# Residual with tokens on partitions, gates multiplied into the output matrices

## The diff under test

The sum `x1` is computed with tokens on partitions. The out-projection takes `h` as the stationary operand and the output matrix as the moving one, so its result has tokens on partitions; the gate, now one number for each column, is multiplied into the output matrix for each sample by GpSimd (`gated_out`), and in the second loop into the matrix `c_wo` (`gated_wo`). The gates are computed as rows of 16 partitions, clamped by GpSimd, written to device memory, and read back one sample at a time, spread over all partitions. The copy `xres` with its loads, and the transposes of `x1`, go; x1 is kept in the place of the input rows. The biases become rows. The convolution, the attention, and the experts compute what they did; the PSUM banks are dealt out anew, and every engine's list has a new order. The experts' biases get a buffer of their own.

```diff
+GATE_LOADS = (0, 4, NS)
-XRES_LOADS = (0, 4, 8, NS)
...
+            def gate_rows_to_dram():
+                sp.wait_ge(ev["gate_rows_ok"], 1)
+                sp.dma_start(gates_d, gate_rows).then_inc(gate_rows_out, 16)
+
+            def gate_rows_of(b):
+
+                if b == 0:
+                    sp.wait_ge(gate_rows_out, 16)
+                wait(sp, ev["out_g_ok"], b - 1)
+                wait(sp, ev["bias2_ok"], b - 1)
+                sp.dma_start(gate_row_of[b % 2][:, :], gates_d[b:b + 1, :].broadcast_to([P, 2 * D])
+                             ).then_inc(gate_rows_back[b % 2], 16)
...
             for b in range(NS):
                 spread_taps(b)
                 if b == 0:
-                    load_xres(0)
+                    gate_rows_to_dram()
+                if b == 1:
+                    gate_rows_of(0)
+                if b >= 1:
+                    gate_rows_of(b)
                 if 1 <= b < 3:
                     load_x(b + 1)
-                if 2 <= b < 4:
-                    load_xres(b - 1)
...
             def residual_bias(b):
                 wait(pool, ev["x1_ok"], b)
-                if b in XRES_LOADS:
-                    pool.wait_ge(xres_in[XRES_LOADS.index(b)], 16)
-                xs = xres[:, b, :]
-                nc.gpsimd.tensor_tensor(xs, xs, gate_bias[:, 0, b:b + 1].broadcast_to([P, T]),
-                                        ALU.add).then_inc(ev["xb_ok"], 1)
+                wait(pool, ev["out_g_ok"], b + 1)
+                xs = x_rows(b)
+                nc.gpsimd.tensor_tensor(xs, xs, over_rows(out_g_of[b % 2][:, IC + 1, :]), ALU.add).then_inc(ev["xb_ok"], 1)
...
             def keep_residual(b):
                 wait(pool, ev["x1_ok"], b + 1)
-                nc.gpsimd.tensor_scalar(xres[:, b, :], x1[:, :], gate_bias[:, 1, b:b + 1], None,
-                                        ALU.add).then_inc(ev["x1_kept"], 1)
+                wait(pool, ev["bias2_ok"], b + 1)
+                nc.gpsimd.tensor_tensor(x_rows(b), x1[:, :, :], over_rows(bias2_of[b % 2]), ALU.add).then_inc(ev["x1_kept"], 1)
...
+            def gated_out(b):
+                pool.wait_ge(gate_rows_back[b % 2], 16 * (b // 2 + 1))
+                wait(pool, ev["out_g_ok"], b)
+                wait(pool, ev["out_mm"], b - 1)
...
+                gate = gate_row_of[b % 2][:, 0:D].unsqueeze(1).broadcast_to([P, IC + 2, D])
+                nc.gpsimd.tensor_tensor(out_g_of[b % 2], out_w[:, :, :], gate, ALU.mult).then_inc(ev["out_g_ok"], 1)
+
+            def gated_bias2(b):
...
+                nc.gpsimd.tensor_tensor(bias2_of[b % 2], bias2_row[:, :], gate_row_of[b % 2][:, D:2 * D],
+                                        ALU.mult).then_inc(ev["bias2_ok"], 1)
...
+            def gated_wo(b):
+                wait(pool, ev["v2w_mm"], b - 3)
+                if b in GATE_LOADS:
+                    pool.wait_ge(gates2_in[GATE_LOADS.index(b)], 16)
+                nc.gpsimd.tensor_tensor(wo_of[b % 4], part("c_wo"), gates2[:, b, :], ALU.mult).then_inc(ev["wo_ok"], 1)
...
             def project_out(b):
-                for c in range(IC):
-                    ins = mm(out_ps, out_t[:, c, :], h[:, c, :], c == 0, False)
+                wait(pe, ev["out_g_ok"], b + 1)
+                wait(pe, ev["x1_ok"], b)
+                for i in range(TT):
+                    for c in range(IC):
+                        ins = mm(out_ps[:, i, :], h[:, c, i * P:(i + 1) * P], out_g_of[b % 2][:, c, :], i == 0 and c == 0, False)
                 ins.then_inc(ev["outa_mm"], 1)
 
             def project_mlp(b):
                 wait(pe, ev["zsilu_ok"], b + 1)
-                mm(out_ps, out_m[:, :], z_silu2[:, :], False, True).then_inc(ev["out_mm"], 1)
-
-            def residual_to_tokens(b):
-                wait(pe, ev["x1_ok"], b + 1)
-                wait(pe, ev["p_ok"], b + 4)
                 for i in range(TT):
-                    ins = flip(x1_ps[:, i, :], x1[:, i * P:(i + 1) * P])
-                ins.then_inc(ev["x1_mm"], 1)
+                    ins = mm(out_ps[:, i, :], z_silu2[:, i * P:(i + 1) * P], out_g_of[b % 2][:, IC, :], False, i == TT - 1)
+                ins.then_inc(ev["out_mm"], 1)
...
             def residual(b):
                 wait(dve, ev["out_mm"], b + 1)
                 wait(dve, ev["xb_ok"], b + 1)
+                wait(dve, ev["n2_ok"], b)
                 wait(dve, ev["x1_kept"], b)
-                v.scalar_tensor_tensor(out=x1[:, :], in0=out_ps, scalar=mod[:, 2, b:b + 1], in1=xres[:, b, :],
-                                       op0=ALU.mult, op1=ALU.add).then_inc(ev["x1_ok"], 1)
+                v.tensor_tensor(x1[:, :, :], out_ps, x_rows(b), ALU.add).then_inc(ev["x1_ok"], 1)
...
             def outputs2(b):
                 wait(pe, ev["p2T_ok"], b + 1)
                 wait(pe, ev["xo_ok"], b)
-                for c in range(HC):
-                    ins = mm(y2_ps, v2w[:, c, :], p2_t[:, c, :], c == 0, c == HC - 1)
+                for i in range(TT):
+                    for c in range(HC):
+                        ins = mm(y2_ps[:, i, :], p2_t[:, c, i * P:(i + 1) * P], v2w[:, c, :], c == 0, c == HC - 1)
                 ins.then_inc(ev["y2_mm"], 1)
```

More of the change, by code:

```diff
@@ L158, in adaln_block_kernel @@
         z_bias = sb("z_bias", 2)
-        out_m = sb("out_m", D)
+        out_w = sb("out_w", IC + 2, D)
+        bias2_row = sb("bias2_row", D)
+        gate_row_of = [sb(f"gate_row_{i}", 2 * D) for i in range(2)]
         slot_q = sb("slot_q", S)
@@ L222, in adaln_block_kernel @@
         p2_of = [carve(TT, HS) for _ in range(2)]
+        wo_of = [carve(D) for _ in range(4)]
         mx2_of = [carve(HC, TT * HPC) for _ in range(2)]
@@ L367, in _ @@
                 load_experts(3 * (2 + i) + 2)
+            sp.wait_ge(ev["u_mm"], 1)
+            for i in range(2):
+                b = slice(GATE_LOADS[i], GATE_LOADS[i + 1])
+                rows = gates_d.rearrange("(o b) d -> o b d", o=1)[:, b, D:2 * D]
+                sp.dma_start(gates2[:, b, :], rows.broadcast_to([P, b.stop - b.start, D])).then_inc(gates2_in[i], 16)
             for t in range(NS):
                 sp.wait_ge(ev["xo_ok"], t + 1)
-                sp.dma_start(out[:, bass.ds(t, 1), :], xres[:, bass.ds(t, 1), :]).then_inc(stored, 16)
+                sp.dma_start(out[:, t, :, :], x_rows(t)).then_inc(stored, 16)
             sp.wait_ge(stored, 16 * NS)
@@ L434, in lead @@
                 row_root(2)
+                gate_rows_clamped()
+                out_copy()
                 row_root(3)
+                gated_out(0)
                 inner_root(0)
+                gated_bias2(0)
                 row_root(4)
+                gated_out(1)
+                residual_bias(0)
+                gated_bias2(1)
                 row_root(5)
-                residual_bias(0)
+                inner_root(1)
                 keep_residual(0)
+                row_root2(0)
+                gated_out(2)
@@ L451, in lead @@
-                keep_residual(2)
                 row_root2(2)
                 residual_bias(3)
+                gated_out(4)
+                keep_residual(2)
+                row_root(8)
+                inner_root(4)
                 residual_bias(4)
-                row_root(8)
+                gated_bias2(4)
+                row_root2(3)
+                keep_residual(3)
+                gated_out(5)
+                gated_out(6)
+                inner_root(5)
+                row_root(9)
@@ new lines, in lead @@
+                keep_residual(4)
+                row_root2(4)
+                residual_bias(5)
+                gated_bias2(5)
+                inner_root(6)
+                row_root(10)
+                gated_bias2(6)
+                residual_bias(6)
+                keep_residual(5)
+                row_root2(5)
+                gated_out(7)
+                gated_out(8)
+                inner_root(7)
+                row_root(11)
+                residual_bias(7)
+                row_root2(6)
@@ L457, in _ @@
+                keep_residual(6)
+                gated_bias2(7)
+                row_root(12)
+                inner_root(8)
+                row_root2(7)
+                gated_out(9)
+                residual_bias(8)
+                keep_residual(7)
+                inner_root(9)
+                row_root(13)
+                gated_bias2(8)
+                residual_bias(9)
+                row_root2(8)
+                keep_residual(8)
             pool.wait_ge(pool_ready, 1)
             lead()
-            for t in range(4, 15):
+            for t in range(9, 16):
@@ L480, in probs2 @@
                                         ALU.mult).then_inc(ev["p2_ok"], 1)
+            def gated_wo(b):
[3 more added lines that the diff above has]
+                nc.gpsimd.tensor_tensor(wo_of[b % 4], part("c_wo"), gates2[:, b, :], ALU.mult).then_inc(ev["wo_ok"], 1)
             def slot2(t):
+                if exists(t):
+                    gated_wo(t)
+                if exists(t + 1):
```

(200 more changed lines are left out.)

708 lines of the change are left out of this document (361 added, 347 removed).

## What the kernel has to compute

```python
mod = (_silu(L0_c) @ L0_wmod).reshape(L0_c.shape[0], 6, 1, -1)
sa, ca, ga, sb, cb, gb = (mod[:, 0], mod[:, 1], mod[:, 2], mod[:, 3], mod[:, 4], mod[:, 5])
ga = (2 * (ga >= 0) - 1) * jnp.maximum(jnp.abs(ga), 0.25)
gb = (2 * (gb >= 0) - 1) * jnp.maximum(jnp.abs(gb), 0.25)
h = _layernorm(x, axis=-1) * (1 + ca) + sa
x = x + ga * _L0_attn_ref(h, ...)   # in-projection, gated causal convolution, layer norm, MLP, out-projection
h = _layernorm(x, axis=-1) * (1 + cb) + sb
x = x + gb * _L0_ffn_ref(h, ...)    # slots attend to tokens, 16 experts work on the slots, tokens attend to slots
```

## Baseline

| what | before |
|---|---|
| median of 3 runs | 231.1 us (230.93 to 233.02) |
| the profiled execution | 231.82 us, its span 230.0 us |
| PE, PEld busy | 216.5, 171.5 us |
| DVE, ACT, POOL busy | 177.9, 129.9, 95.9 us |
| 20 to 40 us: matmuls, DVE busy, POOL busy, DMA share | 139, 14.62 us, 10.99 us, 0.95 |
| 40 to 60 us: the same | 161, 17.58 us, 11.02 us, 0.69 |
| 60 to 80 us: the same | 190, 18.14 us, 10.21 us, 0.68 |
| 140 to 160 us: the same | 174, 13.04 us, 4.98 us, 0.27 |
| 200 to 230 us: the same | 195, 24.31 us, 15.43 us, 0.17 |

### Its profile

One profiled execution on the slowest core, in us unless ns is written; L12 is line 12 of the kernel. 1 busy time (PEld: TensorE's weight loads), 2 busy tenths in 40 slices (PEclk: granted clock), 3 DMA queues, 4 the chain that ended last, 5 costly groups with the idle time before them and its releaser, 6 DMA issues.

```text
span 230.0 us, 5500 instructions
## 1 busy us (share of the span) xinstructions
PE 216.5 (94%) x1910; PEld 171.5 (75%) x1910; DVE 177.9 (77%) x634; ACT 129.9 (56%) x328; POOL 95.9 (42%) x172
## 2 busy tenths in 40 slices
PE   8999989999999999999989998999999779999984
PEld 8887667787898898898879686766736657877762
DVE  2775878987988988987876788754484399999981
ACT  2246166457548457547646464678666345676661
POOL 3313636553743653553351455200100346567640
PEclk9999999999999999999999999999999999999998
DMA  6699989847955756955950999200000001111112
GB/s 217 212 330 370 362 309 321 310 182 255 326 210 198 261 213 219 353 195 197 358 186 29 284 226 343 111 0 4 1 0 3 3 0 45 49 47 60 58 46 68
DMA packets 16155, 40.03 MB, mean 174 GB/s; under 512 B 1792, under 2 KB 3968, under 8 KB 14592
## 3 DMA queue, kind: packets, MB, share of 16 engines
q1 hardware_dynamic: 16128, 39.69, 50.0%
HBM read 20.71 MB, written 2.10 MB: 99 GB/s over the span
## 4 chain that ended last, share of the span: by engine, by line
PE 55%; DVE 19%; POOL 9%; DMA 5%; ACT 5%; issue 4%; SPq 1%; ACTq 0%; POOLq 0%; DVEq 0%
PE ps L770 44%; PE ps L773 12%; DVE work L1676 4%; DVE prob L1630 4%; DVE work L1662 3%; DMA x_in<-x_tok 3%; DMA sw<-setup_w 2%; POOL xres L408 2%; POOL rsh L387 2%; POOL xres L394 2%; DVE xres L1686 2%; DVE work L1681 1%; ACT work L528 1%; DVE work L1353 1%; SPq L339 1%
## 5 line engine op out<-in xcount | busy, mean ns | idle before, releaser
L770 PE MATMUL ps<-work,sw 128*128 128x256 f32 x192 | 48.9, 387 | 0.4 <-DVE work L1273 0.4
L773 PE MATMUL ps<-sw,work 128*128 128x128 f32 x258 | 42.2, 276 | 3.0 <-ACT val L550 1.4
L773 PEld LDWEIGHTS ps<-sw,work 128*128 128x128 f32 x258 | 31.4, 141 | 13.2 <-ACT work L528 4.1
L770 PEld LDWEIGHTS ps<-work,sw 128*128 128x128 f32 x192 | 34.0, 190 | 6.5 <-issue 2.1
L528 ACT ACTIVATE work<-ps,rsh 128x128 f32<-128x128 f32 x32 | 10.0, 364 | 31.5 <-POOL rsh L387 31.3
L394 POOL TENSOR_TENSOR xres<-xres,gate_bias 128x256 f32<-128x256 f32 x16 | 10.0, 622 | 42.2 <-DVE work L1353 42.2
L387 POOL TENSOR_TENSOR rs<-ve,half_neg 128x2 f32<-128x2 f32 x33 | 23.4, 708 | 2.6
L479 POOL TENSOR_TENSOR work<-work 128x512 f32<-128x512 f32 x16 | 16.9, 1059 | 14.5 <-DVE work L1681 14.4
L770 PE MATMUL ps<-w,sw 128*32 128x256 f32 (+1 forms) x384 | 21.5, 348 | 0.8 <-ACT work L528 0.7
L385 POOL TENSOR_TENSOR ve<-mv,eps 128x2 f32<-128x2 f32 x33 | 6.6, 199 | 35.5 <-DVE mv L1259 28.4
L770 PE MATMUL ps<-prob_t,work 128*128 128x256 f32 x64 | 17.7, 400 | 2.1 <-ACT prob_t L716 0.9
(11 more groups left out here) (135 smaller groups left out, 480.1 us busy)
## 6 DMA issues: line engine op xcount, KB each, us to landing
w<-p SPq DMA_DIRECT2D x64, 257.5 KB, 2.7
w<-e_w SPq DMA_DIRECT2D x6, 1024.0 KB, 6.6
wg<-e_wg SPq DMA_DIRECT2D x4, 1024.0 KB, 5.1
out<-xres SPq DMA_DIRECT2D x16, 128.0 KB, 1.7
w<-e_w SPq DMA_DIRECT2D x1, 1280.0 KB, 8.5
xres<-x_feat SPq DMA_DIRECT2D x2, 512.0 KB, 5.8
xres<-x_feat SPq DMA_DIRECT2D x1, 1024.0 KB, 7.9
x_in<-e_b SPq DMA_DIRECT2D x4, 256.0 KB, 5.2
```

Source lines behind the costliest of these rows:

```text
L770: return nc.tensor.matmul(dst, lhs, rhs, start=first, stop=last)
L773: return nc.tensor.transpose(dst, src, ident)
```

## Measured

Run time went up by 6.1%.

The changed kernel takes 246.34 us (median of 6 runs, 243.82 to 247.29) against 231.01 us for the kernel before (230.65 to 233.02): a ratio of 1.061, with a 95% interval of 1.0573 to 1.0647. It is slower by about 15 us. The profiled execution took 246.47 us, its span is 244.7 us.

A forecast was written before the change was run, and what follows sets the result against it. TensorE was taken to set the rhythm in the middle of the first loop, VectorE in the second. TensorE's saving, fill and drain gave 231.1 - 2.4 - 1.5 - 0.5, about 226.7 us, range 221.5 to 232.

The forecast's parts named there:

- a saving on TensorE: Middle of the first loop: fewer transposes save TensorE net 0.18 us a sample, about 2 to 2.9 us over 11 to 16 samples.
- a shorter fill: Start of the first loop: the second load of `xres` goes, a gate-row chain comes; 1 to 2 us gained.
- a shorter drain: Drain: the step from sum to second layer norm loses a hand-over to TensorE, perhaps another 0.5 us.
- does not bind by amount: GpSimd with its new products has some 5.4 us of work in 8.2, so its amount of work does not bind.
- the second load of `xres`: Fill: GpSimd stands 3.5 us ahead of `residual_bias` of sample 4, said to wait for this load, which goes.
- the second loop would stay at VectorE's rhythm: Second loop: VectorE keeps setting the rhythm and `gated_wo` fits beside it; no term in the sum.
- The strongest counter-case: GpSimd's roots queue behind products, samples wait 0.3 us or more, gate rows late at start: 234 us; over 1% slower 0.17.

## Review

### Why the prediction was wrong

The forecast was 226.7 us, from a saving on TensorE, a shorter fill and a shorter drain; it took GpSimd's new products for free, since their sum fitted in a slot. Measured were 246.34 us against 231.01 us.

The main cause is that GpSimd's new products hold VectorE. While GpSimd multiplies 128x512 elements (1.30 us a sample), those of VectorE's products, sums and normalisations that read only SBUF stand still; a sum of two columns grew from 0.14 to 1.20 us and ended with the product. With the two products replaced by inverse roots of about the same length on two columns, on top of the two repairs told next, the kernel went from 238.65 to 232.84 us, 5.8 us, and with the products cut to two columns to 232.76 us.

Second, and nearly as large, the load of the gate rows, in the one queue of transfers, waited for the last small product and pushed a load of expert weights against the taps of the next sample (the windows that the convolution reads), for which TensorE once waited 4.25 us. With four row buffers in place of two the kernel took 240.74 us, 5.6 us less; in the traces the one long step between two residual sums (the sums `x1` of two samples) went from 13.15 to 8.89 us, 4.3 us, and the rest was there at the first sum already and stays open. A third, smaller loss is the way of the gate rows through memory at the start: the first two rows taken from an input gave another 2.1 us on top of the buffers (238.65 us), and 1.5 us without them, with intervals that overlap. With all three losses treated so, the ratio to the kernel before is 1.003 to 1.005.

The start was only half undone by this: the first residual sum still came at 28.5 to 28.8 us against 25.64, with TensorE waiting over 2 us for taps. From the first sum to the last one the kernels with roots and with products of two columns take 118.0 and 117.6 us, and the kernel before 120.4 us. So the change does save 2.4 to 2.8 us in the loop once the products are out of the way, and the late start takes it back.

Point by point:

- That TensorE's slot of 8.40 us would fall by 0.18 us was a fair estimate of TensorE's work, and the products hid it: with them the slot was 8.74 us, and with products of two columns 8.31 us, 0.09 us below the kernel before. Half of the forecast saving thus showed in the middle of the loop.
- That GpSimd's work, some 5.4 us in a slot of 8.2, "does not bind by amount" was true (with its list kept as long by roots, nothing was lost) and was the wrong question. This is the step that failed: the price of the products was taken on GpSimd's own clock (1.06 us read from a product of the same size, 1.30 measured), and not on VectorE's, where it was put at nothing. VectorE was busy 18.14 of 20 us, which leaves 0.8 us in a slot, and the products cost it 9.1 us over 14 samples (188.6 us busy with them, 179.5 with roots), 0.65 us a sample.
- That the fill would gain 1 to 2 us was wrong in its sign, and its ground was a misread row. The 3.5 us for which GpSimd stands were put down to the second load of `xres`, the second copy of x; that load had landed by 28.9 us, 16 us before this wait began, and what ended the wait at 48.6 us was VectorE's sum of the sample before. Nothing was there to gain: even with products of two columns from the third sample on the stretch from the first sum to the sixth took 39.75 us, against 39.68 before. And the first sum came 6.4 us later, in good part since the first inverse root of the inner layer norm stood in GpSimd's list behind a product that waited 8.24 us for its row.
- That the drain would shorten by 0.5 us by the lost hand-over is not shown: from the eleventh sum to the last one the kernel before takes 38.7 us and the changed one 38.5 us. With products of two columns it is 36.3 us, but no run parts the hand-over from the rest of the new order, and from the last sum to the first output the changed kernel takes 0.6 us more.
- That the second loop would stay at VectorE's rhythm with `gated_wo` beside it was right: 36.0 us from first to last output before, 36.3 us after.
- The strongest counter-case, 234 us, named roots behind products, every sample late by 0.3 us, and late gate rows. Its 0.3 us is what the rhythm lost (8.40 to 8.72 us), but not by waiting roots: in the changed order a list as long, without the data, lost nothing. They can cost elsewhere: with one such product put into the kernel before, ahead of the roots, ScalarE's wait for them grew from 31.3 to 48.7 us, and the kernel took 249.80 us. The wait of the queue for GpSimd was not in the counter-case.

### What to carry to other kernels

Before moving elementwise work to GpSimd, price it on VectorE too: count which VectorE instructions read only SBUF and are products, sums or normalisations (reductions were not held here), and take each large GpSimd product or sum as time in which they stand. A change can make such an instruction too: the normalisation after the sum read PSUM before, at 401 ns, and reads SBUF now, at 336 ns alone and 691 ns beside large GpSimd work. A transfer that waits for a compute engine held every transfer behind it in this kernel's one queue, so give its target enough buffers that the wait is over when its turn comes. And work whose input comes through memory is better placed behind the short steps that the other engines wait for than in front of them; that order was not tried here.

### What the runs showed of the hardware that was not expected

- GpSimd's inverse roots on two columns (0.69 us) did not lengthen VectorE's instructions beside them: two normalisations took 0.57 us there, and with 28 more such roots in the loop, in place of 14 pairs of products, VectorE was busy 179.5 us, as low as with products of two columns (179.9 us). GpSimd's large products and sums held it: beside a sum of 128x256 the normalisation after the sum took 655 ns, and 337 ns alone.
- Only some of VectorE's instructions were held: a reduction within SBUF took 413 ns beside GpSimd's products of 128x256 and 128x128 and 409 ns alone, and the convolution, with one operand in PSUM, 473 ns beside large GpSimd work and 475 ns alone.
- The same GpSimd shape had two prices. A 128x512 product took 1058 ns in the second loop, where each number of the second operand serves 16 columns, and 1299 ns where its row of 128 is read again for each of four blocks; the bias sum of 128x256 took 622 ns with one number for each partition and 753 ns with a row. That the pattern is the reason was not tried by itself.
- After TensorE's wait of 4 us for the taps its granted clock fell. The windows after (stretch, length, then busy us and number of instructions for PE, PEld, DVE, ACT and POOL, the granted clock, the DMA's share, GB/s) show it one stretch later, 0.67 from 112 to 116 us:

```profile
108.00:112.00 4.00, 0.41 (x2) 0.00 (x1) 2.20 (x13) 2.48 (x8) 3.63 (x8) 1.00 1.07 416
112.00:116.00 4.00, 3.34 (x39) 2.71 (x40) 1.08 (x5) 0.00 (x0) 2.04 (x3) 0.67 1.06 389
```

A mean of 0.67 is a mix of the levels 1.2 and 2.4 GHz; so the step of 13 us holds the wait and part of the work after it at the lower clock. With four row buffers the wait and this stretch are both gone.
